# Causal self-attention of one decoder stage, rebuilt on 32-row tiles with fp32 queries and keys kept in SBUF

## The diff under test

Queries and keys stay in SBUF as fp32. The projection weights are spread so that each head has a slot of 32 partitions: 16 rows of features, and a 17th row that holds minus one on the side of the keys and the maximum on the side of the queries. The scores are fp32 matmuls of 16 rows (first pass) or 17 rows (second pass), each head in its own 32 rows of the array. The maxima are turned on TensorE and added into the 17th row by VectorE; no part of the data goes through HBM. The work is cut in eight blocks of four heads by 512 queries, ordered by two lists and a table (`AHEAD`) that says how far the first pass is ahead at each item of the second. The sum of each softmax row is spread over its slot by a matmul, VectorE takes the reciprocal of 128x512 at a time, and GpSimd multiplies. The output projection reads the slots as they lie, `x` enters as a matmul with the identity, and the bias is added to `x` early by GpSimd. Normalization goes in groups of two tiles.

```diff
-UNITS = [(h, t, kc) for t in range(BT) for h in range(G) for kc in range(t // 4 + 1)]
+SLOT = 32
+BLOCKS = [(0, 0), (0, 1), (1, 0), (1, 1), (2, 0), (2, 1), (3, 1), (3, 0)]
+def second_pass():
+    items = [("project", 0, 0), ("project", 0, 1), ("values", 0), ("project", 1, 0), ("project", 1, 1), ("values", 1)]
+    for b, (i, qc) in enumerate(BLOCKS):
+        if b in (1, 2):
+            items += [("project", b + 1, c) for c in range(2)]
+        items += [("exp", b, kt, hp) for kt in range(4 * qc + 4) for hp in range(G // 2)]
+    return items
...
-            mm = eng.matmul(ps[:, bank, 0:w], qs[i % SLOTS][0:STACK, h, t * P:(t + 1) * P],
-                            ks[i % SLOTS][0:STACK, h, kc * BANK:kc * BANK + w], start=True, stop=not diagonal)
-            if diagonal:
-                mm = eng.matmul(ps[:, bank, w - P:w], sh.ident_bf, sh.masks.mask_q, start=False, stop=True)
+        def head(h):
+            return slice(SLOT * h, SLOT * h + DH)
+            eng.matmul(bank_a(n)[:, 0:w], qT[head(h), i, t * P:(t + 1) * P], kT[head(h), i, kc * BANK:kc * BANK + w],
+                       start=not diagonal, stop=True, skip_group_check=diagonal).then_inc(s["filled"], 1)
+                    many = 2 if n + 1 < hi and FIRST[n + 1][0] == "score" else 1
+                    for k in range(many):
+                        bars(n + k)
+                    for k in range(many):
+                        score(n + k)
...
+        def second(n, e, b, kt, hp):
+            for k in range(2):
+                rows = slice(SLOT * (2 * hp + k), SLOT * (2 * hp + k) + DH + 1)
+                mm = eng.matmul(banks_b(n)[:, k, 0:w], kT[rows, i, kt * P:(kt + 1) * P], qT[rows, i, qc * BANK + first:(qc + 1) * BANK],
+                                start=True, stop=True)
...
-def write_parts(sh, name, tasks, scratch, weights, hT, start):
+    A0, RA, B0, RB, ACC = 0, 3, 3, 2, 7
...
+                eng.tensor_reduce(mx[:, r, kc, t % 4, h:h + 1], bank_a(n)[:, 0:w], AX_X, ALU.max).then_inc(s["emptied"], 1)
...
+                eng.scalar_tensor_tensor(qT[:, i, cols(qc)], bank_a(n), sum_row, qT[:, i, cols(qc)], ALU.mult, ALU.add)\
+                    .then_inc(s["emptied"], 1)
...
+                eng.reciprocal(rc[:, b % 2, :], bank_a(n)).then_inc(s["emptied"], 1)
...
-            mm = eng.matmul(dst, sh.ones_row[0:1, :], bo[0:1, 0:D], start=False, stop=True)
+            eng.matmul(ps[:, OUT_BANKS[p], :], sh.ident, sh.x[:, OUT_TILES[p]:OUT_TILES[p] + 2, :], start=True, stop=False)
+            add_out(p, range(NG - 1))
...
-        ([norms, causal_masks, self_attention], 0),
+        ([causal_masks, self_attention], 0),
```

More of the change, by code:

```diff
@@ L1198, in pool @@
                           base=0, pattern=[[-1, P]], channel_multiplier=1).then_inc(made, 1)
[L1201 to L1251, removed]
-    LAG = 2
[L1254 to L1257, removed]
@@ new lines, with first_pass @@
+SLOT = 32
+BLOCKS = [(0, 0), (0, 1), (1, 0), (1, 1), (2, 0), (2, 1), (3, 1), (3, 0)]
+def first_pass():
+    turn_after, rows_after = 3, 3
+    items = []
+    for b, (i, qc) in enumerate(BLOCKS):
+        scores = [("score", b, t, kc, h) for t in range(4 * qc, 4 * qc + 4) for kc in range(qc + 1) for h in range(G)]
+        late = [("turn", b - 1)] * (b > 0) + [("share", b - 1 - rows_after)] * (b > rows_after)
+        items += scores[:turn_after] + late + scores[turn_after:]
+    return items + [("turn", len(BLOCKS) - 1)] + [("share", b) for b in range(4, 7)]
@@ new lines, in self_attention, with bank_a, banks_b, at_turn @@
+def self_attention(sh):
+    ins, ps = sh.ins, sh.psum
+    before = sh.done
+    mark = sh.top
+    xn = sh.take("p (t d) -> p t d", NT * D, t=NT)
+    hT = sh.take("p (c s) -> p c s", DC * TOK, c=DC)
+    qT, kT = (sh.take("p (i s) -> p i s", NG * S, i=NG) for _ in range(2))
+    v = sh.take("p (t h n) -> p t h n", BT * HEADS * SLOT, t=BT, h=HEADS)
+    oT = sh.take("p (i s) -> p i s", NG * S, i=NG)
+    w_all = sh.take("p (k c n) -> p k c n", 3 * DC * D, k=3, c=DC)
+    w_qk = sh.take("p (k c i n) -> p k c i n", 2 * DC * NG * P, k=2, c=DC, i=NG)
+    wo = sh.take("p (i n) -> p i n", NG * D, i=NG)
+    bo = sh.take(None, D)
+    ls, lb = sh.take(None, DC), sh.take(None, DC)
+    own_row, sum_row, minus = sh.take(None, 1), sh.take(None, 1), sh.take(None, 1)
+    spread = sh.take("p (h n) -> p h n", P, h=G)
+    RX = 6
+    mx = sh.take("p (r k t h) -> p r k t h", 2 * 2 * 4 * G, r=2, k=2, t=4)
+    tops = sh.take("p (r t h n) -> p r t h n", 2 * 4 * P, r=2, t=4, h=G)
+    ex = sh.take("p (r h s) -> p r h s", RX * 2 * BANK, r=RX, h=2)
+    rc = sh.take("p (r s) -> p r s", 2 * BANK, r=2)
+    gn = GroupNorm(sh, "f0n")
+    run, Q = gn.use(), gn.N
+    s = {k: sh.sem("f0_" + k) for k in (
+        "x_in", "kept", "qk_in", "v_in", "o_in", "wo_zeroed", "made", "tops_made", "turned", "hT_made", "spread_qk", "v_ones",
+        "filled", "emptied", "topped", "maxed", "second", "copied", "exped", "masked", "av_done", "kept_out", "shared",
+        "share_made", "inverted", "scaled", "based", "opened", "closed", "x_done")}
+    FIRST, SECOND = first_pass(), second_pass()
+    A0, RA, B0, RB, ACC = 0, 3, 3, 2, 7
+    EXPS = [n for n, item in enumerate(SECOND) if item[0] == "exp"]
+    CUT = [e for e, n in enumerate(EXPS) if SECOND[n][2] >= 4 * BLOCKS[SECOND[n][1]][1]]
+    LAST = [max(e for e, n in enumerate(EXPS) if SECOND[n][1] == b) for b in range(len(BLOCKS))]
+    LAG = 2
+    TURNS = (0, 1, 2, 7)
+    OUT_TILES, OUT_BANKS = (4, 6, 0, 2), (0, 1, 2, 0)
+    def bank_a(n):
+        return ps[:, A0 + n % RA, :]
+    def banks_b(n):
+        at = B0 + 2 * (n % RB)
+        return ps[:, at:at + 2, :]
+    def at_turn(b):
+        return FIRST.index(("turn", b))
@@ L1261, in span @@
         return first, BANK - first
[L1263 to L1298, removed]
@@ L1312, in masks @@
[L1312 to L1322, removed]
@@ L1324, in take_rows @@
[L1324 to L1359, removed]
@@ new lines, in copies_to, with exps_to, wait_emptied, wait_projected @@
+    def copies_to(n):
+        return sum({"project": 2, "values": 4}[item[0]] for item in SECOND[:n] if item[0] != "exp")
+    def exps_to(n):
+        return sum(1 for item in SECOND[:n] if item[0] == "exp")
+    def wait_emptied(eng, n):
+        if n >= RB:
+            if SECOND[n - RB][0] == "exp":
+                eng.wait_ge(s["exped"], exps_to(n - RB + 1))
+            else:
+                eng.wait_ge(s["copied"], copies_to(n - RB + 1))
+    def wait_projected(eng, i, c):
+        eng.wait_ge(s["copied"], copies_to(SECOND.index(("project", i, c)) + 1))
@@ L1652, in sync @@
[L1652 to L1665 removed]
+        for k, w in enumerate(("wq", "wk")):
+            eng.dma_start(w_all[:, k], ins["L0_ffn_" + w].rearrange("(c p) n -> p c n", p=P)).then_inc(s["qk_in"], 16)
@@ new lines, in sync, with pool, scale @@
+        eng.wait_ge(s["wo_zeroed"], 1)
+        rows = ins["L0_ffn_wo"].rearrange("(i h d) n -> h d i n", i=NG, h=G)
+        for h in range(G):
+            eng.dma_start(wo[SLOT * h:SLOT * h + DH], rows[h]).then_inc(s["o_in"], 16)
+    def pool(eng):
+        gn.pool(eng)
+        eng.wait_ge(s["qk_in"], 32)
+        for k in range(2):
+            for c in range(DC):
+                src = w_all[:, k, c, :].rearrange("p (h d) -> p h d", d=DH)
+                dst = w_qk[:, k, c].rearrange("p i (h n) -> p (i h) n", h=G)
+                for half in range(2):
+                    eng.tensor_copy(dst[:, :, half * DH:(half + 1) * DH], src).then_inc(s["spread_qk"], 1)
+        eng.memset(v[:, :, :, DH:], 1.0).then_inc(s["v_ones"], 1)
+        eng.memset(tops, 0.0).then_inc(s["tops_made"], 1)
+        eng.memset(wo, 0.0).then_inc(s["wo_zeroed"], 1)
+        eng.tensor_copy(spread, sh.ident.rearrange("p (h n) -> p h n", h=G)[:, :, DH:DH + 1].to_broadcast([P, G, SLOT]))\
+            .then_inc(s["share_made"], 1)
+        eng.wait_ge(s["kept"], 16)
+        eng.wait_ge(s["o_in"], 16 * (1 + G))
+        for q in range(Q):
+            gn.wait_normed(eng, q, run)
+            rows = sh.x[:, pair(q), :]
+            eng.tensor_tensor(rows, rows, bo.unsqueeze(1).to_broadcast([P, gn.GT, D]), ALU.add).then_inc(s["based"], 1)
+        def scale(b):
+            i, qc = BLOCKS[b]
+            eng.wait_ge(s["emptied"], FIRST.index(("share", b)) + 1)
+            eng.tensor_tensor(oT[:, i, cols(qc)], oT[:, i, cols(qc)], rc[:, b % 2, :], ALU.mult).then_inc(s["scaled"], 1)
+        for e in CUT:
+            b = SECOND[EXPS[e]][1]
+            if e == min(n for n in CUT if SECOND[EXPS[n]][1] == b) and b >= 3:
+                scale(b - 3)
+            eng.wait_ge(s["exped"], e + 1)
+            corner = ex[:, e % RX, :, 0:P]
+            eng.affine_select(out=corner, in_=corner, compare_op=ALU.is_ge, fill=0.0, base=0,
+                              pattern=[[0, 2], [1, P]], channel_multiplier=-1).then_inc(s["masked"], 1)
+        for b in range(5, 7):
+            scale(b)
@@ new lines, in scalar, with keep_out @@
```

(235 more changed lines are left out.)

312 lines of the change are left out of this document (16 added, 296 removed), and 4 rows, old and new, of the table AHEAD.

## The program it belongs to

```python
h = layernorm(x, ln1_scale, ln1_shift)          # x is [2, 1024, 256]
q = (h @ wq).reshape(b, t, 16, 16)
k = (h @ wk).reshape(b, t, 16, 16)
v = (h @ wv).reshape(b, t, 16, 16)
scores = einsum('bqhd,bkhd->bhqk', q, k)
scores = where(key after query, -inf, scores)
attn = softmax(scores / sqrt(16), axis=-1)
ctx = einsum('bhqk,bkhd->bqhd', attn, v).reshape(b, t, 256)
x = x + ctx @ wo + bo
```

## Where the time went without the edit

| | before |
|---|---|
| time, median of 3 (range) | 1907.59 us (1900.85 to 1948.85) |
| profiled execution, its own time | 1901.87 us |
| its span, slowest core (all cores) | 1900.1 us (1875.5 to 1900.1) |
| busy PE / DVE / ACT / POOL | 72% / 68% / 48% / 50% |
| mean granted TensorE clock, all cores | 0.786 to 0.803 |

### Profiler output for the unedited kernel

One profiled execution on the slowest core, in us unless ns is written; L12 is line 12 of the kernel. 1 busy time (PEld: TensorE's weight loads), 2 busy tenths in 40 slices (PEclk: granted clock), 3 DMA queues, 4 the chain that ended last, 5 costly groups with the idle time before them and its releaser, 6 DMA issues. The chain is left out here.

```text
span 1900.1 us, 18299 instructions; the slowest of 8 cores (1875.5 to 1900.1 us)
## 1 busy us (share of the span) xinstructions
PE 1369.2 (72%) x5638; PEld 686.6 (36%) x5638; DVE 1288.8 (68%) x1933; ACT 904.9 (48%) x1651; POOL 951.9 (50%) x607
## 2 busy tenths in 40 slices
PE   7386667767676686766549837588876993789768
PEld 3032223222222232212122314233245993346557
DVE  1599999999999999999985444566222113656432
ACT  3576666766667666665544332244621221213220
POOL 0598879898898988989741042011203223300000
PEclk9597777978778787877669658688857897789779
DMA  2938375474645648365300015630018992570000
GB/s 54 202 77 189 72 131 122 98 171 89 142 93 113 147 84 177 78 145 125 72 23 1 1 44 120 58 40 7 1 45 281 296 297 61 163 189 1 26 0 7
DMA packets 105338, 191.99 MB, mean 101 GB/s; under 512 B 39988, under 2 KB 61060, under 8 KB 101912
## 3 DMA queue, kind: packets, MB, share of 16 engines
q1 hardware_dynamic: 100056, 149.52, 36.3%
q0 software_dynamic: 5184, 41.29, 7.1%
HBM read 161.82 MB, written 27.79 MB: 100 GB/s over the span
## 5 line engine op out<-in xcount | busy, mean ns | idle before, releaser
L670 POOL TENSOR_TENSOR arena<-arena 128x1024 f32<-128x1024 f32 x256 | 596.7, 2358 | 30.7 <-DVE psum L934 20.8
L934 DVE TENSOR_TENSOR_SCAN psum<-psum,arena 128x512 f32<-128x512 f32 x384 | 474.2, 1248 | 32.0 <-ACT psum L823 24.9
L823 ACT ACTIVATE psum<-arena 128x512 f32<-128x512 f32 x512 | 346.3, 689 | 146.8 <-DVE arena L899 135.9
L1035 PE MATMUL psum<-arena 128*32 128x512 f32 x1024 | 173.2, 762 | 197.0 <-DVE arena L899 120.0
L899 DVE TENSOR_TENSOR arena<-psum,arena 128x512 f32<-128x512 f32 x384 | 259.0, 675 | 0.0
L934 DVE TENSOR_TENSOR_SCAN arena<-psum,arena 128x512 f32<-128x512 f32 x128 | 159.4, 1246 | 15.3 <-POOL arena L670 6.7
L645 POOL TENSOR_TENSOR arena<-arena 128x1024 f32<-128x1024 f32 x64 | 150.5, 2351 | 30.6 <-DVE arena L934 26.0
L973 PE MATMUL psum<-arena 128*128 128x512 f32 x256 | 138.3, 691 | 4.1 <-DVE arena L908 3.1
L1035 PEld LDWEIGHTS psum<-arena 128*32 128x32 f32 x1024 | 23.4, 120 | 311.4 <-DVE arena L899 212.0
L1367 DVE TENSOR_REDUCE arena<-psum 128x1 f32<-128x512 f32 (+3 forms) x192 | 97.0, 553 | 50.0 <-PE psum L1430 40.9
L986 PE MATMUL psum<-arena 128*128 128x512 f32 x256 | 113.7, 597 | 8.6 <-ACT arena L721 8.6
(11 more groups left out here) (395 smaller groups left out, 2288.4 us busy)
## 6 DMA issues: line engine op xcount, KB each, us to landing
arena<-mb_dt_rows SPq DMA_DIRECT2D x124, 512.0 KB, 10.0
mb_dt_rows<-arena SPq DMA_DIRECT2D x32, 512.0 KB, 11.8
arena<-mb_bc_rows SPq DMA_DIRECT2D x28, 512.0 KB, 10.7
arena<-f_parts SPq DMA_DIRECT2D x48, 128.0 KB, 7.4
arena<-L_ffn_w SPq DMA_DIRECT2D x10, 512.0 KB, 10.0
arena<-L_attn_in_proj_w SPq DMA_DIRECT2D x8, 512.0 KB, 13.6
f_parts<-arena SPq DMA_DIRECT2D x12, 256.0 KB, 5.3
arena<-l_k_parts SPq DMA_DIRECT2D x24, 128.0 KB, 4.8
```

Of the source, the lines that this page charges most:

```text
L670: eng.tensor_tensor(drive[:, v % RD], dt_units[:, i % 2, j:j + 2, 1, :], bc_units[:, g % 2, 0, q:q + 1, :].to_broadcast([P, 2, BANK]), ALU ...
L823: eng.activation(state(u), dt_units[:, i % 2, j, 0, :], ACT.Exp, scale=a_neg[:, g // BLOCK % 2, p:p + 1]).then_inc(decay_ready, 1)
L934: eng.tensor_tensor_scan(hidden(u), state(u), drive[:, u // 2 % RD, u % 2, :], first, ALU.mult, ALU.add).then_inc(scanned, 1)
L1035: mm = eng.matmul(ps[32 * k:32 * k + 32, Y + m % 2, :], sums, hc[:, (u - j + k) % RW, :], start=False, stop=q == NP - 1)
```

## Expected

VectorE was to set the pace of the changed phase, with TensorE under 150 us: 24 to the first score + 146 loop + 22 end = 192 us, 85 under 277, giving 1825 us, range 1788 to 1864.

## On the chip

Change in run time: +9.7%.

The changed kernel is slower: 2087.40 us, median of 4 runs (2084.88 to 2092.02), where the kernel before, run again beside it, took 1909.42 us. The ratio is 1.0965, with a 95% interval of 1.0918 to 1.1012. Nearly all of the loss lies in the changed phase. From its first vector instruction to that of the next phase it took 277.2 us before and takes 457.5 us now, 180.3 us more; the spans differ by 190.2 us. These are the slowest cores, core 1 before and core 4 now. On core 4 in both kernels the phase went from 262.5 to 457.5 us, 195.0 of the 200.5 us by which its span grew; over the eight cores the phase was 262.5 to 277.2 us before and is 453.5 to 457.6 us now.

The account below looks back on a forecast made before the run.

Parts of the forecast that it names:

- The step that failed: TensorE in the changed phase: both score passes, 288 full fp32 matmuls, cost about 80 us; all TensorE work under 150 us.
- The first score: Start of the changed phase: the first score comes after about 24 us, where it came 48 us in before.
- The end: End of the changed phase: last reciprocal and output projection, part of it done ahead, put at 22 us.
- VectorE's maxima: Loop of the changed phase: the maxima stay and keep VectorE busy for 97 us.
- seven reciprocals: VectorE in the loop of the changed phase: seven 128x512 reciprocals at 3.35 us each, 23 us.
- the eight turned rows: VectorE in the loop of the changed phase: eight turned rows of maxima, about 6 us.
- VectorE's sum: Loop of the changed phase: maxima 97, reciprocals 23, turned rows about 6 and waiting 20 us, together 146 us.
- the waiting: VectorE in the loop of the changed phase: 20 us allowed for waiting.
- The way to the other side: Score passes: 32-row fp32 matmuls do not overlap, passes take 156 us, phase about 286, kernel 1917; within 2% 0.08.

## Review

### Why the prediction was wrong

It forecast 1825 us with a range of 1788 to 1864, and gave slower 2 chances in 100. The kernel took 2087.4 us.

**The cause.** The changed phase, alone between barriers, went from 277.2 to 457.5 us because TensorE's work for the scores grew and its clock fell. The old kernel formed scores with bf16 matmuls of 96 and 99 rows, one record each. The new one uses fp32 matmuls of 16 and 17 rows, two records each, which keep one or two of the array's four row strips at work, and the granted clock of most of the phase is 1.2 GHz. TensorE was busy for 425.75 us where it had been for 213.75. With queries and keys as bf16 and nothing else changed the score passes had half the records, the mean clock was 0.68, the phase took 274.0 us and the kernel as long as before the change (ratio 1.0039, interval 0.9986 to 1.0091): this is the number that shows the main cause. With the fp32 kept, but the first pass run over all 128 rows, the mean clock went from 0.60 to 0.94 and the phase to 359.4 us, although those matmuls could then not share the array.

An estimate splits the growth of the busy time. Times the mean clock, it was 213.75 x 0.78 = 167 us of full-speed work before and 425.75 x 0.60 = 255 us after. At the old clock that would take 255 / 0.78 = 327 us, so about 114 us come from more work and about 98 us from the lower clock. The phase grew by only 180 of these 212 us, since TensorE's idle time in it shrank from 63 to 32 us.

**The step that failed.** The prediction said that an fp32 matmul of 512 columns costs 0.54 us alone and 0.15 us when four share the array, and that the two passes together cost about 80 us if two share it, so that TensorE stays under 150 us and VectorE sets the pace. TensorE was busy for 425.75 us. The two costs were right for a record and wrong for a matmul. In the trace of the kernel before, the projections are 16 matmuls in the program (4 tasks, 2 halves, 2 contraction steps) and 32 records, 17.4 us in all: 1.09 us for each. The count was on the same row as the time. With it the passes (288 full matmuls, shared by two) come to an estimated 288 x 1.09 / 2 = 157 us at the clock of those rows. The Trainium skill, "FP8 and Floating Point Precision", section TensorE Precision Notes, says that true fp32 takes 4 passes through the array. The rows agree: the bf16 groups had half as many records, of about half the mean length (452 ns against 854 ns, at mean clocks of 0.68 and 0.60).

**The second miss: the clock.** The prediction took the clock of the old phase over without a word. The old score matmuls used 96 of 128 rows; the new ones use 16 at a time, and the clock falls to 0.50 in stretches where TensorE is busy for all of 30 us. With the first pass on 128 rows those stretches ran at 1.00; that edit also ended the sharing in the first pass, and no run separates the two fully. With both misses the first pass was busy for 190.0 us and the second for 161.3, or 255.9 us counted once where they overlap, in place of about 80.

**What held.** The first score came after 16 us (24 forecast). The end, from the last exponential to the next phase, took 21.5 us (22). VectorE's maxima took 101.6 us (97), its seven reciprocals 23.5 us (23), the eight turned rows 6.0 us (6). Heads do share the array by rows: two products take 1.92 us at the lower clock where one alone takes about 1.68. In VectorE's sum only the waiting was badly wrong, and that decided the outcome: 20 us allowed, while VectorE idled 267.1 us before the maxima, 265.2 of them for TensorE.

**The way to the other side.** The prediction's case for no gain was that the fp32 matmuls do not overlap. They did overlap, and the kernel was slower than that case (1917 us forecast for it) all the same, since the cost it shared out was half of the true one and was paid at half the clock.

**What the order of issue had to do with it.** Little, as far as it was tried. Issuing the second pass by four heads at once shortened the phase by 9 us and the kernel by nothing that could be measured.

### What to carry to other kernels

Before a duration of a row is used as the price of an instruction in the source, divide the row's count by the number of calls in the source; for fp32 matmuls it is 2 here. Packing small-row matmuls side by side saves array time, but a stretch made of them ran at 1.2 GHz even with TensorE busy throughout, so price such a stretch at that level. Swapping three-part bf16 stacks for fp32 tiles took the split and the HBM trip away at the start (32 us sooner to the first score), and the phase still grew by 180 us: what lies on the engine that sets the loop is what counts.

### What the runs showed of the hardware

- TensorE's granted clock differed with how much of the array worked, though the engine was busy either way. With the same number of records the mean clock of the phase was 0.60 with 16 rows in the first pass, two heads side by side, and 0.94 with 128 rows, nothing side by side in that pass; in stretches with TensorE busy for all of 30 us it was 0.50 and 1.00.
- Full-array matmuls between row tiles are dear beyond their own length. Adding 384 of them in bf16 cost 212 us, and adding the same columns in the row tiles cost 77 us (534.9 less 457.5, one run), at the same mean clock of 0.56. About half of the 212 us was sharing lost between the two passes (their time went from 255.9 to 362.2 us).
- A product alone in its row tile takes as long as two that share the array: 2.07 us for one and 2.08 us for two, of 512 columns in fp32 at the lower level.
- Using more of the array can be the faster way: with 128 rows and nothing shared in the first pass the kernel gained an estimated 90 us on the version with shared row tiles (ratios to before 1.0501 and 1.0965). That kernel computes other maxima, of sums over four heads, so it shows the cost and is no replacement.
